# Ten table look-ups on TensorE instead of eight, with the rounded table read from PSUM by VectorE

**Profile.** How to read it: one execution, slowest core, us unless ns; L and a number is a source line. 1 busy time by engine, 2 the same in 40 slices (tenths; PEclk the granted TensorE clock), 3 DMA queues, 4 the chain that set the end, 5 groups by cost and what they waited for, 6 DMA issues and landing times.

```text
span 127.7 us, 3365 instructions
## 1 busy us (share of the span) xinstructions
PE 95.5 (75%) x1474; PEld 79.6 (62%) x1474; DVE 52.4 (41%) x104; ACT 50.9 (40%) x83; POOL 81.8 (64%) x79
## 2 busy tenths in 40 slices
PE   6959291799979998693199699348586994677992
PEld 3536280677847886482199597357466984567891
DVE  1389938407999692233401044401030152014211
ACT  4375894548829931036311063122016112403120
POOL 2288977978888897878777878777778787000000
PEclk9999999769999999999657999995555599689999
DMA  1999987382097995212121212121212121000000
GB/s 52 258 277 283 248 237 217 80 246 62 21 266 217 224 282 167 67 46 62 41 59 49 65 48 62 41 51 51 64 49 60 42 67 41 21 5 5 0 0 0
DMA packets 6686, 13.20 MB, mean 103 GB/s; under 512 B 1863, under 2 KB 2889, under 8 KB 6672
## 3 DMA queue, kind: packets, MB, share of 16 engines
q1 hardware_dynamic: 4224, 8.01, 23.2%
q0 software_dynamic: 2304, 4.72, 13.8%
q10 hardware_dynamic: 144, 0.26, 0.8%
HBM read 12.98 MB, written 0.00 MB: 102 GB/s over the span
## 4 chain that ended last, share of the span: by engine, by line
POOL 53%; PE 18%; issue 18%; DMA 8%; POOLq 1%; DVE 1%
POOL rows L270 53%; PE h_full_ps L402 6%; PE gram_ps L356 5%; DMA rows<-in_tbl,ids_sb 4%; DMA ids_sb<-in_ids_gathered 4%; PE h_ps L323 2%; PE last_bank_ps L323 1%; PE last_bank_ps L311 1%; POOLq L74 1%; PE h_ps L333 1%; PE pairs_ps L311 1%; PE h_full_ps L343 1%; DVE h_t L569 0%; PE pairs_ps L382 0%; DVE y L575 0%
## 5 line engine op out<-in xcount | busy, mean ns | idle before, releaser
L270 POOL DMA_INDIRECT rows<-in_tbl,ids_sb x72 | 81.1, 1126 | 25.8 <-issue 21.3
L549 DVE TENSOR_SCALAR one_hot<-lookup_ids,row_number 125x512 fp32r<-125x512 int32 x52 | 21.6, 487 | 7.5 <-PE h_full_ps L294 3.8
L356 PE MATMUL gram_ps<-feats 128*32 128x27 f32 x1024 | 14.8, 209 | 6.3 <-issue 5.1
L290 PE MATMUL h_full_ps<-one_hot,table_high 125*128 125x512 f32 x64 | 18.5, 413 | 0.0
L356 PEld LDWEIGHTS gram_ps<-feats 128*32 128x32 f32 x1024 | 12.8, 125 | 8.8 <-issue 7.8
L294 PE MATMUL h_full_ps<-one_hot,table_low 125*128 125x512 f32 x64 | 18.1, 407 | 0.0
L198 ACT COPY feats<-pairs_ps 128x512 f32<-128x512 f32 x8 | 8.4, 1047 | 23.5 <-PE pairs_ps L311 23.5
L402 PE MATMUL h_full_ps<-pairs_t,w_pairs_sb 117*128 117x128 f32 x96 | 15.3, 321 | 0.0
L294 PEld LDWEIGHTS h_full_ps<-one_hot,table_low 125*128 125x128 f32 x64 | 12.9, 201 | 3.0
L402 PEld LDWEIGHTS h_full_ps<-pairs_t,w_pairs_sb 117*128 117x128 f32 x96 | 14.5, 236 | 0.2 <-issue 0.2
L290 PEld LDWEIGHTS h_full_ps<-one_hot,table_high 125*128 125x128 f32 x64 | 11.9, 193 | 2.3
(11 more groups left out here) (44 smaller groups left out, 87.9 us busy)
## 6 DMA issues: line engine op xcount, KB each, us to landing
table<-in_tbl SPq DMA_DIRECT2D x8, 448.0 KB
lookup_ids<-in_ids_looked_up SPq DMA_DIRECT2D x7, 256.0 KB, 4.5
rows<-in_tbl,ids_sb POOLq DMA_INDIRECT x72, 2.7
w_pairs_sb<-in_w_pairs SPq DMA_DIRECT2D x1, 702.0 KB
w_sb<-in_W_top SPq DMA_DIRECT2D x1, 512.0 KB
w_dense_sb<-in_w_dense SPq DMA_DIRECT2D x1, 512.0 KB
table<-in_tbl SPq DMA_DIRECT2D x8, 52.0 KB
lookup_ids<-in_ids_looked_up ACTq DMA_DIRECT2D x1, 256.0 KB, 4.4
```

The costliest lines, as they stand in the source:

```text
L270: nc.gpsimd.indirect_dma_start(out=rows[place][:, slot, :], out_offset=None, in_=gathered_tables[slot], in_offset=bass.IndirectOffsetOnAxi ...
L290: nc.tensor.matmul(lookup_ps[j % 2], table_high[j % SPLIT_BUFFERS][:, c * DIM:(c + 1) * DIM], one_hot[j % 2][c][:, :], start=(c == 0), sto ...
L356: last = nc.tensor.matmul(gram_ps[SLOTS * s:SLOTS * (s + 1), i, 0:FEATS], feats[:, i, s, :], feats[:, i, s, 0:FEATS], start=True, stop=Tru ...
L549: nc.vector.tensor_scalar(one_hot[j % 2][c][:, :], lookup_ids[0:LOOKUP_PARTS, j, :], row_number[0:LOOKUP_PARTS, c:c + 1], None, ALU.is_equ ...
```

**Timings so far.**

| | before |
|---|---|
| time, median of 3 runs | 129.16 us (128.73 to 130.38) |
| time of the profiled execution | 129.51 us |
| its span | 127.7 us |
| busy PE, PEld | 95.5 us (75%), 79.6 us (62%) |
| busy DVE, ACT | 52.4 us (41%), 50.9 us (40%) |
| busy POOL | 81.8 us (64%) |
| granted TensorE clock, mean | 0.88 |
| moved by DMA | 13.20 MB, mean 103 GB/s |

**Computes.**

```python
e = jnp.stack([tbl_f[ids[:, f]] for f in range(26)], axis=1)      # (512, 26, 128)
sd = jnp.einsum('bfd,bd->bf', e, dense)
ss = jnp.einsum('bfd,bgd->bfg', e, e)
z = jnp.concatenate([dense, sd, ss[:, iu, ju]], axis=1)           # pairs f < g
h = jnp.concatenate([z, dense], axis=1)                           # (512, 607)
h = jnp.maximum(h @ W_top1 + b_top1, 0.0)                         # (512, 512)
h = jnp.maximum(h @ W_top2 + b_top2, 0.0)                         # (512, 256)
y = h @ W_top3                                                    # (512, 1)
```

**Modification.** Ten fields are looked up (the eight tables of 1,000 rows and two of 1,250 rows, which have 10 chunks), and 16 are gathered, in four full banks and 64 indirect DMAs; each tile has a buffer of its own for its rows, so no gather waits for a transpose. ScalarE copies the first 1,024 columns of the rounded table to PSUM, and VectorE subtracts from there; the last 256 columns of a 10-chunk table are subtracted from SBUF as before. VectorE makes the one-hots of all chunks but one (before, of 6 or 7 of 8), ScalarE that of one. The banks of tile 0 are transposed after look-ups 1, 2, 4 and 6 instead of 0 to 4. The PSUM bank of the fifth gather bank goes to the copy of the rounded table.

```diff
@@ -8,15 +8,19 @@
 TABLE_ROWS = [1250, 125000, 1000, 12500, 1250, 1000, 1250, 12500, 1000, 1250, 12500, 12500, 1250,
               1000, 1000, 1250, 1000, 1000, 12500, 1000, 12500, 12500, 1250, 12500, 1250, 1250]
-LOOKUPS = 8
-LOOKED_UP = [f for f in range(FIELDS) if TABLE_ROWS[f] == min(TABLE_ROWS)][:LOOKUPS]
+LOOKUPS = 10
+LOOKED_UP = sorted(range(FIELDS), key=lambda f: TABLE_ROWS[f])[:LOOKUPS]
 GATHERED = [f for f in range(FIELDS) if f not in LOOKED_UP]
 GATHERS = len(GATHERED)
-LOOKUP_CHUNKS = 8
-LOOKUP_PARTS = min(TABLE_ROWS) // LOOKUP_CHUNKS
-
-DVE_CHUNKS = [7 if j % 2 else 6 for j in range(LOOKUPS)]
-ACT_CHUNKS = [LOOKUP_CHUNKS - chunks for chunks in DVE_CHUNKS]
+LOOKUP_PARTS = 125
+CHUNKS_OF = [TABLE_ROWS[f] // LOOKUP_PARTS for f in LOOKED_UP]
+LOOKUP_CHUNKS = max(CHUNKS_OF)
+CHUNK_COUNTS = sorted(set(CHUNKS_OF))
+CHUNKS_IN_ALL = sum(CHUNK_COUNTS)
+FIRST_ROW_NUMBER = [sum(CHUNK_COUNTS[:CHUNK_COUNTS.index(chunks)]) for chunks in CHUNKS_OF]
+
+DVE_CHUNKS = [chunks - 1 for chunks in CHUNKS_OF]
+ACT_CHUNKS = [CHUNKS_OF[j] - chunks for j, chunks in enumerate(DVE_CHUNKS)]
 DVE_CHUNKS_BEFORE = [sum(DVE_CHUNKS[:j]) for j in range(LOOKUPS)]
 ACT_CHUNKS_BEFORE = [sum(ACT_CHUNKS[:j]) for j in range(LOOKUPS)]
...
@@ -24,6 +28,8 @@
 TILES = BATCH // TILE
 QUAD = 4
 GROUPS = TILE // QUAD
+
+BANKS_AFTER = {1: 0, 2: 1, 4: 2, 6: 3}
 SLOTS = 32
 FEATS = FIELDS + 1
...
@@ -83,12 +89,12 @@
         ids_sb = sb("ids_sb", [128, TILES * GATHERS], i32)
-        rows = [sb(f"rows{place}", [128, GATHERS, DIM]) for place in range(PLACES)]
+        rows = [sb(f"rows{t}", [128, GATHERS, DIM]) for t in range(TILES)]
         dense_rows = sb("dense_rows", [128, TILES, DIM])
...
@@ -124,7 +129,7 @@
         gram_halves_ps = gram_ps[:, :, :].rearrange("p (c i) f -> p c (i f)", c=2)
         early_gram_ps = [gram_halves_ps[:, c, :].rearrange("p (n b) -> p n b", n=PER_BANK) for c in range(2)]
         early_pairs_ps = [pairs_ps[:, c, :].rearrange("p (n b) -> p n b", n=PER_BANK) for c in range(2)]
-        bank_ps = [early_pairs_ps[0], early_pairs_ps[1], early_gram_ps[0], early_gram_ps[1], last_bank_ps[:, :, :]]
+        bank_ps = [early_pairs_ps[0], early_pairs_ps[1], early_gram_ps[0], early_gram_ps[1]]
         assert ROW_BANKS <= len(bank_ps)
...
@@ -132,8 +137,10 @@
         dense_ps = gram_halves_ps[:, 0, :]
         lookup_ps = [h1_full_ps[:, c, :] for c in range(2)]
-        second_ps = [h2_ps[:, 0:TILE], last_bank_ps[:, PER_BANK - 1, :]]
-        score_ps = h2_ps[0:1, TILE:2 * TILE]
+        second_ps = [h2_ps[:, c, 0:TILE] for c in range(J2)]
+        HIGH_COLUMNS = 2 * 512
+        high_ps = h2_ps[0:LOOKUP_PARTS, :, :].rearrange("p c n -> p (c n)")
+        score_ps = h2_ps[0:1, 0, TILE:2 * TILE]
         ids_loaded = sem("ids_loaded")
         lookup_ids_loaded = [sem(f"lookup_ids_loaded{j}") for j in range(LOOKUPS)]
...
@@ -216,12 +229,13 @@
             sp.dma_start(ids_sb[:, :], ids_gathered).then_inc(ids_loaded, 16)
             def load_table(j):
-                rows_first = 112 * LOOKUP_CHUNKS
-                sp.dma_start(table[j % TABLE_BUFFERS][0:112, :],
-                             lookup_tables[j][0:rows_first, :].rearrange("(p c) d -> p (c d)", c=LOOKUP_CHUNKS)
+                chunks = CHUNKS_OF[j]
+                rows_first = 112 * chunks
+                sp.dma_start(table[j % TABLE_BUFFERS][0:112, 0:chunks * DIM],
+                             lookup_tables[j][0:rows_first, :].rearrange("(p c) d -> p (c d)", c=chunks)
                              ).then_inc(table_loaded[j % TABLE_BUFFERS], 16)
-                sp.dma_start(table[j % TABLE_BUFFERS][112:LOOKUP_PARTS, :],
-                             lookup_tables[j][rows_first:, :].rearrange("(p c) d -> p (c d)", c=LOOKUP_CHUNKS)
+                sp.dma_start(table[j % TABLE_BUFFERS][112:LOOKUP_PARTS, 0:chunks * DIM],
+                             lookup_tables[j][rows_first:, :].rearrange("(p c) d -> p (c d)", c=chunks)
                              ).then_inc(table_loaded[j % TABLE_BUFFERS], 16)
             load_table(0)
...
@@ -259,18 +275,13 @@
             pool.wait_ge(ids_loaded, 16)
             for t in range(TILES):
-                place = min(t, PLACES - 1)
                 for bank in range(ROW_BANKS):
-
-                    if t >= PLACES:
-                        pool.wait_ge(bank_transposed, (t - 1) * ROW_BANKS + bank + 1)
-                        pool.nop(nofuse=True)
                     for slot in slots_of(bank):
                         ids_column = t * GATHERS + slot
                         nc.gpsimd.indirect_dma_start(
-                            out=rows[place][:, slot, :], out_offset=None, in_=gathered_tables[slot],
+                            out=rows[t][:, slot, :], out_offset=None, in_=gathered_tables[slot],
                             in_offset=bass.IndirectOffsetOnAxis(ap=ids_sb[:, ids_column:ids_column + 1], axis=0),
-                        ).then_inc(gathered[place][bank], 16)
+                        ).then_inc(gathered[t][bank], 16)
         @block.tensor
         def _(pe):
...
             pe.wait_ge(ones_set, 1)
             for _ in range(WARM_UP):
-                nc.tensor.matmul(h2_ps[0:1, 0:128], ones[:, 0:1], ones[:, :], start=True, stop=True)
+                last = nc.tensor.matmul(h2_ps[0:1, 0, 0:128], ones[:, 0:1], ones[:, :], start=True, stop=True)
+            last.then_inc(warmed_up, 1)
             pe.wait_ge(ident_set, 1)
             pe.wait_ge(dense_loaded, 16)
...
@@ -421,10 +430,8 @@
             for j in range(LOOKUPS):
                 look_up(j)
-                if j < ROW_BANKS:
-                    transpose_bank(0, 0, j)
-            for bank in range(LOOKUPS, ROW_BANKS):
-                transpose_bank(0, 0, bank)
+                if j in BANKS_AFTER:
+                    transpose_bank(0, BANKS_AFTER[j])
             interact_and_classify(0, False, True)
             for t in range(1, TILES - 1):
                 interact_and_classify(t, True, True)
...
@@ -439,8 +446,17 @@
                 if j >= SPLIT_BUFFERS:
                     act.wait_ge(looked_up, j - SPLIT_BUFFERS + 1)
-                nc.scalar.copy(table_high[j % SPLIT_BUFFERS][:, :], table[j % TABLE_BUFFERS][:, :]
+                columns = CHUNKS_OF[j] * DIM
+                nc.scalar.copy(table_high[j % SPLIT_BUFFERS][:, 0:columns], table[j % TABLE_BUFFERS][:, 0:columns]
                                ).then_inc(table_high_split, 1)
+
+            def show_table_high(j):
+                act.wait_ge(table_high_split, j + 1)
+                if j == 0:
+                    act.wait_ge(warmed_up, 1)
+                else:
+                    act.wait_ge(table_low_split, j)
+                nc.scalar.copy(high_ps, table_high[j % SPLIT_BUFFERS][:, 0:HIGH_COLUMNS]).then_inc(high_in_psum, 1)
             def copy_lookup(j):
                 act.wait_ge(looked_up, j + 1)
...
@@ -526,11 +543,13 @@
                 if j == 0:
                     act.wait_ge(dense_transposed, 1)
                     nc.scalar.copy(resident[:, 0, :], dense_ps).then_inc(dense_copied, 1)
+                if j + 1 < LOOKUPS:
+                    show_table_high(j + 1)
                 if j + 2 < LOOKUPS:
                     split_table_high(j + 2)
                 copy_lookup(j)
-                if j in ACT_BANKS:
-                    copy_transposed_bank(0, j)
+                if BANKS_AFTER.get(j) in ACT_BANKS:
+                    copy_transposed_bank(0, BANKS_AFTER[j])
             interact_and_classify(0, False, True)
             for t in range(1, TILES - 1):
                 interact_and_classify(t, True, True)
...
@@ -547,13 +566,20 @@
                     dve.wait_ge(looked_up, j - 1)
                 for c in range(DVE_CHUNKS[j]):
                     nc.vector.tensor_scalar(one_hot[j % 2][c][:, :], lookup_ids[0:LOOKUP_PARTS, j, :],
-                                            row_number[0:LOOKUP_PARTS, c:c + 1], None,
+                                            row_number_column(row_number, j, c), None,
                                             ALU.is_equal).then_inc(dve_one_hot_set, 1)
             def split_table_low(j):
                 dve.wait_ge(table_high_split, j + 1)
-                nc.vector.tensor_tensor(table_low[j % SPLIT_BUFFERS][:, :], table[j % TABLE_BUFFERS][:, :],
-                                        table_high[j % SPLIT_BUFFERS][:, :], ALU.subtract).then_inc(table_low_split, 1)
+                columns = CHUNKS_OF[j] * DIM
+                if columns > HIGH_COLUMNS:
+                    nc.vector.tensor_tensor(table_low[j % SPLIT_BUFFERS][:, HIGH_COLUMNS:columns],
+                                            table[j % TABLE_BUFFERS][:, HIGH_COLUMNS:columns],
+                                            table_high[j % SPLIT_BUFFERS][:, HIGH_COLUMNS:columns], ALU.subtract)
+                dve.wait_ge(high_in_psum, j + 1)
+                nc.vector.tensor_tensor(table_low[j % SPLIT_BUFFERS][:, 0:HIGH_COLUMNS],
```

(58 more changed lines are left out.)

**Estimate beforehand.** Gathers on GpSimd were taken to bound the kernel before, the look-ups to take over after. Look-ups to 58 us plus 59 us of tiles gave a 117 us span, with 1.8 us beside it 118.5 us, range 114 to 124.

**After the run.** Run time went down by 2.8%.

| | before | changed |
|---|---|---|
| time, median | 129.49 us (128.73 to 130.38, 4 runs) | 126.0 us (125.8 to 128.27, 4 runs) |
| ratio, 95% interval | | 0.9719 (0.965 to 0.9787) |
| time and span of the profiled execution | 129.51, 127.7 us | 128.27, 126.5 us |
| busy POOL | 81.8 us | 69.1 us |
| busy DVE, ACT | 52.4, 50.9 us | 65.3, 59.6 us |

A forecast was written before the change was run, and what follows sets the result against it.

The forecast's parts named there:

- The gathers stop being the bound: GpSimd: last gather issued at about 88 us instead of 107.48; gathers alone would allow a span near 108 us.
- eight gathers fewer: GpSimd: the change removes 8 of 72 gathers, worth about 10 us.
- the collisions with the subtraction: Gathers meeting VectorE's subtraction from SBUF: if a PSUM operand stops this, most of eight stretched ones, about 9 us.
- The look-ups take over, through a cycle of load, ScalarE and VectorE: Look-ups: load 4.2 us, ScalarE steps 4.4, subtraction 1.2, nearly 10 us per two tables; ten end at 57 to 59 us.
- TensorE's stalls for gathered banks go: TensorE in the look-ups: its waits for gathered banks, 3.60 us for one bank before, disappear.
- The four tiles in 59 us: Tiles, from Gram start of tile 0: 13 + 15 + 15 us to that of tile 3, then 16 us.
- The sum: Whole kernel: span 58 + 59 = 117 us, with 1.8 us beside it a time of 118.5 us.
- The way to the other side: Look-ups: single PSUM copy chains ScalarE and VectorE, 6.5 us or more each, tiles start at 70 us, time 131 us.

**Why the prediction was right in direction and wrong in size.**

**The gathers stop being the bound: right.** It was forecast that the last gather would be issued at about 88 us instead of 107.48. It was issued at 92.3 us, and tile 3 took its last bank only at 108.7: some 12 us to spare. The chain that ended last holds no gather in the changed kernel, where gathers were 53% of it before. The two terms of the sum, 10 us for eight gathers fewer and 9 us for the collisions with the subtraction, brought 15.2 us together. With the PSUM copy alone, eight look-ups and all 72 gathers kept, the last gather came at 100.1 us, 7.4 us earlier: a gather that meets a subtraction still met one-hots, and took up to 1.3 us beside them, not 0.94. The two more look-ups brought 7.7 us on top of that; with the copy undone and ten look-ups kept, the last gather came at 104.2 us, 3.3 us earlier than before. So the step from 18 to 16 gathered fields was not worth its 10 us; that the one-hots of the two more look-ups (74 on VectorE instead of 52) stretched other gathers is likely, but was not tried by itself. In the look-ups of the changed kernel a gather comes every 1.39 us (5.85 to 54.34, 35 steps) instead of every 1.72 (5.71 to 48.60, 25 steps).

**The look-ups take over, through a cycle of load, ScalarE and VectorE: right, and too short by a tenth.** This is the main cause of the measured outcome: the tiles started at 64.3 us (61.4 in a second trace) instead of 50.5, and that gave back nearly all that GpSimd had won. With a third buffer for the tables, which takes the load out of the cycle, the kernel took 120.89 us and the tiles started at 55.8; with the PSUM copy undone they started at 54.4. The step that failed is the size of a term. The cycle was added up as a load of 4.2 us from issue, 4.4 us of ScalarE and a subtraction of 1.2 us, nearly 10 us for every two tables. 4.2 us was the one load that ScalarE had waited for in the rows shown; in the changed kernel the six such loads of the cycle took 4.2 to 6.5 us from issue to the cast, 5.1 on average. The other terms held: from the start of the cast to the subtraction behind it, it was 4.4 us on average, 4.8 to 4.9 us where a bank copy (1.1 us) or a table of 10 chunks lay in between and 3.9 us where not. So 0.9 of the 1.0 us by which two tables took longer (10.8 us instead of 9.8) is the load. In the second trace the loads took 4.8 us on average and two tables 10.5 us. The tiles started at 61.4 to 64.3 us instead of 58: 3.4 to 6.3 us of the miss. Why some of the loads took longer stays open.

**"TensorE's stalls for gathered banks go": right, and worth nothing here.** Subtractions followed each other every 5.3 us before (8.42 to 45.80, seven steps), with up to 3.6 us of waiting for a gathered bank, and every 5.4 us in the changed kernel, where TensorE waits 8.2 us in all for the subtraction instead. One wait took the place of another. With the PSUM copy undone and ten look-ups kept they came every 4.5 us (8.81 to 49.56, nine steps): there the look-ups did become shorter.

**The four tiles in 59 us: too short by 3 to 4 us.** They took 62.2 and 63.0 us in the two traces. Forecast were 13, 15 and 15 us between the Gram starts (the first matmul of a tile's samples with themselves) and 16 us behind the last; measured were 15.8, 14.0, 16.2 and 16.1 us, and 16.2, 13.9, 17.0 and 15.9 us in the second trace. So the steps that were too short are those of tiles 0 and 2. The Gram stages took 22.7 and 23.1 us in all, against 20.5 before: in them TensorE stands still 9.4 to 10.1 us by "issue", with nothing in the profile to wait for, against 5.1 before. The sum had no term for this. With six more warm-up matmuls ahead, and nothing else changed, these gaps were 6.0 us, the Gram stages 20.1 us, the tiles took 59.1 us (122.5 less 63.37; tile 0 13.6), and the kernel 123.05 us instead of 126.59. The gaps moved with the instruction stream, so the change, which has another number of instructions ahead of the tiles, had moved them too. The granted clock over the tiles was 0.92 and 0.89, and 0.94 with the longer warm-up, so a part of the difference, some 0.9 us, lies outside the Gram stages.

**The sum.** In the second trace of the changed kernel the two misses are 3.4 us (61.4 for 58) and 4.0 us (63.0 for 59), together the 7.4 us by which its span of 124.4 us exceeds the forecast of 117. (58 + 59 + 1.8 us is 118.8 us; the 118.5 us of the prediction is a slip of 0.3 us.) The way to the other side, 6.5 us a look-up, was not reached: 5.4 us.

**What the change is worth by parts.** On one chip, where the fastest run of the kernel before took 127.57 us: the PSUM copy with eight look-ups 122.69 us, ten look-ups without the PSUM copy 126.9 us, both with a third table buffer 120.89 us. Both with two buffers took 126.0 and 126.59 us, in comparisons where the kernel before took 129.49 and 128.73. So the two parts hinder each other, unless the loads are let free; the comparison goes across chips, and differences of a microsecond in it mean nothing.

**What to carry to other kernels.**

When an engine off the path is relieved by handing work to two others in turn, write down the cycle through the buffers (what lets the next load start, and what must follow it before the next release), and take for the load the range over several loads of the trace, not the one that was waited for. Here a third buffer let the tiles start 6 to 8 us earlier. Before adding the second half of a change, price the first alone: here it gave more by itself. And where an engine runs through hundreds of short instructions, look whether its gaps stand at fixed distances in the instruction stream; a few instructions more or less ahead of them can be worth some microseconds.

**What the runs showed of the hardware.**

- In the Gram stages TensorE stopped at places that lie 128 matmul records apart in its stream (126 and 254 of tile 0, 125 and 253 of tile 2), and started again behind the second place 3.45 to 4.01 us after it had started behind the first; with 12 records more ahead all places moved by 12. With the weight loads, 128 matmuls are 256 instructions. The Trainium skill, Runtime: NRT & Kernel Launch, Instruction fetch mechanics, says that instructions are fetched in blocks of 256; the distance agrees with it. It also says that the cost of crossing a block is mostly hidden; here the gaps were 0.4 to 2.7 us each.
- The subtraction from SBUF stretched gathers from 0.94 us to 1.5 to 2.8 us in the kernel before, the one from PSUM did not (0.94 and 0.95 us beside it). The Trainium skill, SBUF — State Buffer, SBUF: two separate sides, says that VectorE and GpSimd share a pair of ports, which an instruction of VectorE with two SBUF inputs takes only against an instruction of GpSimd that reads SBUF. The traces agree, if the gather, which takes its row numbers from `ids_sb` in SBUF, counts as one that reads; which of its accesses is held up was not tried.
- One-hots, with one tensor input from SBUF, stretch a gather too: 1.2 to 1.3 us as a rule, and now and then to the end of the whole series, 3.61 us with the subtraction from SBUF and 3.48 us in the kernel with the third table buffer. The same page of the Trainium skill, Who interferes with whom, says that this kind of instruction can take the shared ports too, and that the order of issue decides who waits; that would fit, but why only some gathers are held so long was not tried.
